# Attention and mixture of experts: a new order of loads, transposes and paddings at the entry into the expert stage

**Trace summary.** One profiled execution on the slowest core, in us unless ns is written; L12 is line 12 of the kernel. 1 busy time (PEld: TensorE's weight loads), 2 busy tenths in 40 slices (PEclk: granted clock), 3 DMA queues, 4 the chain that ended last, 5 costly groups with the idle time before them and its releaser, 6 DMA issues.

```text
span 603.6 us, 14323 instructions
## 1 busy us (share of the span) xinstructions
PE 545.9 (90%) x3900; PEld 417.5 (69%) x3901; DVE 465.8 (77%) x1277; ACT 285.0 (47%) x521; POOL 183.4 (30%) x162
## 2 busy tenths in 40 slices
PE   6999999587774779999999999999999999998992
PEld 5777777477673647676677777777777777775771
DVE  6899996889999687867767786867777786866671
ACT  3999899355364233333433343433343343433340
POOL 4000000007777672232242322323242322324222
PEclk9999999876766779999999999999999999999898
DMA  8957722767874875535644353534444353424110
GB/s 300 406 213 294 277 92 82 245 196 241 293 245 173 248 212 107 113 70 87 75 70 74 70 87 72 84 72 76 83 70 76 70 83 53 73 47 72 26 29 0
DMA packets 69514, 79.31 MB, mean 131 GB/s; under 512 B 43872, under 2 KB 55904, under 8 KB 67296
## 3 DMA queue, kind: packets, MB, share of 16 engines
q1 hardware_dynamic: 56176, 61.47, 34.1%
q0 software_dynamic: 13296, 17.32, 16.8%
HBM read 41.26 MB, written 29.11 MB: 117 GB/s over the span
## 4 chain that ended last, share of the span: by engine, by line
PE 71%; DVE 15%; DMA 5%; issue 4%; SPq 2%; ACT 1%; DVEq 0%; ACTq 0%; POOL 0%; POOLq 0%
PE ps L1596 28%; PE ps L1617 17%; PE ps L1619 8%; PE ps L1438 5%; PE ps L1446 5%; PE ps L1456 5%; DMA zin<-zsplit 3%; DVE bn_st L828 2%; PE ps L1418 2%; DVE x L1157 2%; DVE ps L1143 1%; DVE newton L783 1%; SPq L445 1%; DMA rows_by_expert<-pad_rows 1%; DVE wts L783 1%
## 5 line engine op out<-in xcount | busy, mean ns | idle before, releaser
L1596 PE MATMUL ps<-zin,w_split 128*128 128x256 f16 (+1 forms) x1872 | 202.6, 268 | 12.5 <-DMA zin<-zsplit 12.1
L1596 PEld LDWEIGHTS ps<-zin,w_split 128*128 x1872 | 174.3, 100 | 37.1 <-issue 15.0
L564 POOL DMA_INDIRECT out<-wkv_sb,meta x71 | 110.6, 1558 | 264.0 <-ACT wkv_sb L750 251.0
L1617 PE MATMUL ps<-w_split,hhi 128*128 x568 | 170.9, 379 | 2.1 <-DVE yv L1280 1.3
L729 ACT ACTIVATE hhi<-hx 128x512 f16<-128x512 f32 (+1 forms) x156 | 91.5, 592 | 130.7 <-DVE hx L1292 130.2
L1292 DVE SCALAR_TENSOR_TENSOR hx<-ps,l_scale,b_scaled 128x512 f32<-128x512 f32 (+1 forms) x156 | 106.2, 699 | 19.1 <-PE ps L1596 10.8
L1619 PE MATMUL ps<-w_split,hlo 128*128 x568 | 113.0, 273 | 0.0
L545 POOL DMA_INDIRECT rows_by_expert<-rows,idx x64 | 66.0, 1031 | 146.8 <-ACT rows L670 124.5
L1299 DVE SCALAR_TENSOR_TENSOR hlo<-hx,hhi 128x512 f16<-128x512 f32 (+1 forms) x156 | 99.6, 638 | 6.4 <-ACT hhi L729 0.2
L1619 PEld LDWEIGHTS ps<-w_split,hlo 128*128 128x128 f16 x568 | 55.6, 98 | 61.0
L750 ACT ACTIVATE wkv_sb<-yv,meta 128x256 f32<-128x256 f32 x71 | 36.1, 508 | 108.4 <-DVE yv L1280 104.8
(11 more groups left out here) (189 smaller groups left out, 554.5 us busy)
## 6 DMA issues: line engine op xcount, KB each, us to landing
w_split<-w SPq DMA_DIRECT2D x14, 1024.0 KB, 8.8
rin<-rows_by_expert SPq DMA_DIRECT2D x32, 272.0 KB, 2.7
x_ring<-x SPq DMA_DIRECT2D x16, 512.0 KB, 4.7
q_transposed<-qt_ring SPq DMA_DIRECT2D x8, 512.0 KB, 3.0
qt_ring<-q_transposed SPq DMA_DIRECT2D x8, 512.0 KB, 5.5
out<-x SPq DMA_DIRECT2D x8, 512.0 KB, 6.6
rows_by_expert<-pad_rows SPq DMA_DIRECT2D x9, 272.0 KB, 10.8
w_stage<-w SPq DMA_DIRECT2D x2, 1024.0 KB, 7.4
```

Source lines behind the costliest of these rows:

```text
L564: g.indirect_dma_start(out=out, out_offset=bass.IndirectOffsetOnAxis(ap=meta[:, u, h, E:E + 1], axis=0), in_=y[:, u % 2, h], in_offset=Non ...
L1596: ins = t.matmul(ps[:, k, h * TS:h * TS + W], w, zin[:, u % 2, zz, 0:W], start=(n == 0), stop=(n == 3 * CC - 1))
L1617: t.matmul(ps[:, 4 + h], hhi[u % 2][:, c, h * P:(h + 1) * P], both, start=(c == 0), stop=False)
```

**Old kernel.**

| | before |
|---|---|
| time, median of 3 runs | 604.03 us (603.2 to 605.41) |
| the profiled execution's time, its span | 605.33 us, 603.6 us |
| TensorE products busy | 545.9 us, 90% |
| VectorE busy | 465.8 us, 77% |
| ScalarE busy | 285.0 us, 47% |
| GpSimd busy | 183.4 us, 30% |
| share of TensorE's products (lines 1596, 1617, 1619) in the chain that ended last | 28%, 17%, 8% |
| idle time of TensorE ahead of L1596 products | 12.5 us, of it 12.1 us until DMAs of `zin` |

**Reference program.**

```python
x = x + attention(layernorm(x), Wq, bq, Wk, bk, Wv, bv)      # Q, K = elu + 1, float32
# the second half, on xf = layernorm(x) as (T, D)
gate_probs = softmax(xf @ gate_w.T)
topk_scores, topk_idx = top_k(gate_probs, 2)
topk_scores = topk_scores / sum(topk_scores)
combine[t, topk_idx] = topk_scores
h = relu(einsum('td,ehd->teh', xf, w1) + b1)
expert_out = einsum('teh,edh->ted', h, w2) + b2
x = x + einsum('ted,te->td', expert_out, combine)
```

**Patch.** On SyncE, the first four tiles are loaded together, where the first two were; the load of `b2_sb` moves from ahead of the third load to behind the transposes of tiles 0 and 1; in each slot the transposes of tile k-3 come ahead of the load of tile k; and the paddings run after slots 5, 6 and 7 (three, three, two), where they ran after slots 4 to 7 (two each). ScalarE's half of the split of tile 2 moves to slot 1. VectorE's half for tile 0 moves into the pass of the last attention group, for tile 2 ahead of the last gate pass. TensorE runs ten products of 512 columns with unused results ahead of layer 1 of tile 0, where it ran two, and waits there also for a count of gate steps.

```diff
--- before.py
+++ after.py
@@ -413,15 +413,11 @@
                 for k in range(BACK):
                     sp.wait_ge(scattered[k], SCATTERS * len(range(k, FIRST_GROUPS, BACK)))
                 sp.wait_ge(num_psum, GT * NG)
-                for k in range(2):
+                for k in range(RING):
                     load_rows(0, k)
 
             def load_rows(i, u):
                 j = RING * i + u
-                if early(i, 1) and u == 2:
-                    sp.wait_ge(logit_psum, NG)
-                    sp.wait_ge(wlo, NW - 1)
-                    sp.dma_start(b2_sb[:].rearrange("p e c -> p (e c)"), b2.partition_broadcast(P)).then_inc(b2_in, 16)
                 r = sp.value_load(tile_row[0:1, dyn(j)], min_val=0, max_val=E * CAP)
                 if not early(i, 1):
 
@@ -468,6 +464,9 @@
 
             for k in range(2):
                 turn_rows(0, k)
+            sp.wait_ge(logit_psum, NG)
+            sp.wait_ge(wlo, NW - 1)
+            sp.dma_start(b2_sb[:].rearrange("p e c -> p (e c)"), b2.partition_broadcast(P)).then_inc(b2_in, 16)
 
             def padding(experts):
                 sp.wait_ge(tab_steps, 1)
@@ -488,10 +487,13 @@
                 padding(range(6, E))
                 others()
 
-            staged(sp, NT, [(lambda i, u: None if early(RING * i + u, 2) else load_rows(i, u), 0), (turn_later, 3)],
-                   turn=RING, alike=PAIRS, head=FIRST,
-                   then={4: lambda: padding(range(2)), 5: lambda: padding(range(2, 4)),
-                         6: lambda: padding(range(4, 6)), 7: last_padding})
+            def load_later(i, u):
+                if not early(RING * i + u, RING):
+                    load_rows(i, u)
+
+
+            staged(sp, NT, [(turn_later, 3), (load_later, 0)], turn=RING, alike=PAIRS, head=FIRST,
+                   then={5: lambda: padding(range(3)), 6: lambda: padding(range(3, 6)), 7: last_padding})
 
 
         @block.gpsimd
@@ -752,7 +754,7 @@
 
             def split_once(i, u):
 
-                if not early(RING * i + u, 2):
+                if not early(RING * i + u, 3):
                     split_hi(i, u)
 
             def singles(tiles):
@@ -762,7 +764,7 @@
 
             act.wait_ge(first_tables, 1)
             staged(act, NT, [(split_once, 0), (hi_part, 1), (meta_copy, 0), (weigh, 2)],
-                   turn=RING, alike=PAIRS, second=[(hi_part, 1), (meta_copy, 0)], head=FIRST,
+                   turn=RING, alike=PAIRS, second=[(lambda i, u: split_hi(0, 2), 0), (hi_part, 1), (meta_copy, 0)], head=FIRST,
                    then={FIRST - 3: lambda: singles(range(2)), FIRST - 2: lambda: singles(range(2, 4)),
                          FIRST - 1: lambda: singles(range(4, SINGLES))})
 
@@ -1047,6 +1049,13 @@
                 elif k == 6:
                     hs(v.tensor_tensor, b1s[:], b1_sb[:], hscale[:].unsqueeze(2).broadcast_to([P, E, HC]), ALU.mult)
 
+            def split_lo(i, u):
+                j = RING * i + u
+                H = halves(j)
+                dve.wait_ge(zhi, j + 1)
+                v.tensor_tensor(zsplit[:, u % 2, 0:H, C:2 * C], rin[:, u, 0:H, 0:C].bitcast(F32),
+                                zsplit[:, u % 2, 0:H, 0:C], ALU.subtract).then_inc(zlo, 1)
+
 
             def first_step(k):
                 past, total = singles_past[:, 0:FIRST], sums[:, 0, 0:FIRST]
@@ -1127,6 +1136,8 @@
                         if k == 0:
                             dve.wait_ge(wscale, NB)
                         scale_step(k)
+                        if k == 16:
+                            split_lo(0, 0)
                     if not attend:
                         first_hidden(k)
 
@@ -1251,6 +1262,7 @@
 
                 split_lo(0, 1)
                 low_half(NW - 1)
+                split_lo(0, 2)
                 slot2(NG // 2, 0, attend=False)
                 tail_table(0)
 
@@ -1358,12 +1370,9 @@
                 lo_part(3)
                 beside(7)
 
-            def split_lo(i, u):
-                j = RING * i + u
-                H = halves(j)
-                dve.wait_ge(zhi, j + 1)
-                v.tensor_tensor(zsplit[:, u % 2, 0:H, C:2 * C], rin[:, u, 0:H, 0:C].bitcast(F32),
-                                zsplit[:, u % 2, 0:H, 0:C], ALU.subtract).then_inc(zlo, 1)
+            def split_later(i, u):
+                if not early(RING * i + u, 3):
+                    split_lo(i, u)
 
             def result(i, u):
                 e = expert_of(dve, "dve", RING * i + u)
@@ -1376,7 +1385,7 @@
                 for j in tiles:
                     expert_of(dve, "dve", PAIRS + j)
 
-            staged(dve, NT, [(split_lo, 0), (hidden, 1), (result, 2)], turn=RING, alike=PAIRS, head=FIRST,
+            staged(dve, NT, [(split_later, 0), (hidden, 1), (result, 2)], turn=RING, alike=PAIRS, head=FIRST,
                    second=[(lambda i, u: None, 0)],
                    then={0: last_row_numbers, FIRST - 3: lambda: singles(range(2)),
                          FIRST - 2: lambda: singles(range(2, 4)), FIRST - 1: lambda: singles(range(4, SINGLES))})
@@ -1581,8 +1590,9 @@
                 W = halves(j) * P
                 e = expert_of(pe, "pe", j)
                 if early(j, 1):
-                    keep_warm(warm, 4, 2)
+                    keep_warm(warm, 4, 10)
                     pe.wait_ge(wlo, NW - 1)
+                    pe.wait_ge(gate_steps, GS * (NG - 1))
                 pe.wait_ge(turned[u % 2], turns(i, u))
                 for k in range(4):
                     if not early(j, 1):
```

**Forecast.** The prediction took TensorE to bound the kernel from 199.84 us on; 6.6 + 0.9 + 1.3 + 0.6 - 0.7 - 0.5 = 8.2 us off 604.0 gave 595.8 us, range 592.5 to 600.5.

**Effect.** The edit hardly moved the run time (+0.22%).

| | before | after |
|---|---|---|
| time, median of 20 runs each | 603.56 us (602.15 to 605.41) | 604.88 us (603.51 to 606.84) |
| ratio to before, 95% interval | | 1.0022 [1.0011, 1.0032] |
| the profiled execution's time, its span | 605.33, 603.6 us | 606.84, 605.1 us |
| TensorE products busy | 545.9 us | 547.6 us |
| VectorE busy | 465.8 us | 465.9 us |

The forecast of 595.8 us was wrong by 9 us: the change brings nothing, and measured 0.2% slower. The line of layer 1 on the page after is the first sign that something did move (busy us, mean ns, then idle before and its releaser). The second is what now waits ahead of layer 2.

A forecast was written before the change was run, and what follows sets the result against it.

The forecast's parts named there:

- TensorE carries that to the end: From 199.84 us TensorE bounds the kernel almost without a gap, so the summed 8.2 us reach the end: 595.8 us.
- the removed wait: Ahead of the third tile's layer 1, TensorE's 3.8 us idle goes, with 2.8 us of slow products behind it: 6.6 us.
- let VectorE keep 0.5 us of it: VectorE, nearly full from 203 to 218 us, may keep 0.5 us of the whole gain.
- the way to a slower kernel: Entry to expert stage: crowded queues, three paddings delay fourth or sixth tile's transposes, 4 us gap, 2.8 us clock: 607; slower 0.05.
- The first tile: Its low-half subtraction at 194.76 us moves ahead of the last seven small steps of that VectorE pass: 0.9 us gained.
- two more loads: Ahead of the last store, four loads in place of two cost some 0.7 us of SyncE and queue time.
- The ten products ahead of layer 1: Ahead of the first tile's layer 1, ten instead of two products should hold the clock: 1.3 us gained.
- The sixth tile: Its gap at 256.06 us should close as the load now stands behind its transposes: 0.6 us gained.

**Why the forecast of 8 us was wrong.**

**What was right.** The forecast said that TensorE stood idle for 3.8 us ahead of the third tile, that the products behind the gap ran slowly (8.19 us instead of 5.41), and that the new order of transposes and paddings would end both. It did: after the change these products follow at once and take 5.40 us.

**The step that failed: "TensorE carries that to the end".** The forecast took the removed wait for the whole limit, added its length and that of the slow products, 6.6 us, to the gain, and let VectorE keep 0.5 us of it. But VectorE was nearly as close a limit as TensorE. Counted from the last residual add of the attention part, the changed kernel led by 4.4 us when the third tile's products ended, and by nothing at the start of the fifth tile (57.57 us against 57.52). After the change, from the first hidden value of the second tile to that of the fifth, VectorE's three slots took 12.4, 12.3 and 11.1 us, where two layers of one tile take TensorE 10.4 us. Windows over just these slots in the trace after (busy us of PE, PEld, DVE, ACT, POOL):

```profile
216.42:228.84 12.42, 11.94 (x90) 8.55 (x89) 9.99 (x29) 4.25 (x9) 9.74 (x9) 1.00 0.44 159
228.84:241.12 12.28, 10.28 (x70) 7.39 (x69) 9.68 (x26) 4.25 (x9) 3.47 (x3) 0.86 0.58 135
241.12:252.22 11.10, 11.10 (x87) 8.22 (x85) 8.98 (x21) 4.25 (x9) 2.96 (x2) 1.00 0.74 125
```

VectorE is busy for only 8.98 to 9.99 us of each, which looks like room. The rest is not: 1.2 us in each slot it waits for ScalarE's half of the next tile's split, and ScalarE stands there behind VectorE's own result of an earlier tile. Busy time and this round trip together are 11.2, 10.9 and 10.2 us, and with small waits, for which the profile shows no releaser, each slot is longer than TensorE's 10.4 us. The round trip in the first slot after the change, in brackets (start us, us, what):

```profile
227.97 0.69 DVE L1056 TENSOR_TENSOR zsplit<-rin,zsplit 128x512 f16<-128x512 f32 x1 [1.20 <-ACT zsplit L692]
```

Before the change the same three slots took 37.6 us, of which VectorE waited 2.6 us for products (1.2 ahead of hidden values, 1.4 ahead of a result). The windows over them and the three waits, in the trace before:

```profile
212.58:225.18 12.60, 8.77 (x49) 5.52 (x48) 9.98 (x29) 4.25 (x9) 9.91 (x9) 0.80 0.79 228
225.18:239.09 13.91, 13.91 (x106) 10.61 (x104) 9.82 (x25) 4.25 (x9) 3.30 (x3) 0.94 0.48 112
239.09:250.15 11.06, 11.06 (x88) 8.38 (x86) 8.98 (x20) 4.25 (x9) 2.95 (x2) 1.00 0.56 100
```

```profile
226.63 0.75 DVE L1292 SCALAR_TENSOR_TENSOR hx<-ps,l_scale,b_scaled 128x512 f32<-128x512 f32 x1 [0.64 <-PE ps L1596]
...
234.75 0.48 DVE L1277 SCALAR_TENSOR_TENSOR yv<-ps,y_scale,b_sb 128x256 f32<-128x256 f32 x1 [1.41 <-PE ps L1619]
...
239.09 0.75 DVE L1292 SCALAR_TENSOR_TENSOR hx<-ps,l_scale,b_scaled 128x512 f32<-128x512 f32 x1 [0.54 <-PE ps L1596]
```

That, and not 6.6 us, was about all that earlier products could give in these slots; they came down to 35.8 us, 1.8 less. In the trace of the kernel before with a longer opening run the slots took 36.6 us with 1.8 us of such waits, so even this amount differs from one execution to the next. TensorE's saved wait came back as 2.0 us of idle time ahead of the fourth tile, 1.7 us of slower products behind it (7.08 us instead of 5.40) and 0.5 us ahead of layer 2 of the second tile.

Three runs show it. With the fourth tile's split moved ahead of the first tile's results (603.06 us, 0.9985 of the kernel before, interval 0.996 to 1.001), the gap ahead of the fourth tile went and one of 1.9 us stood ahead of the fifth, with the paddings unchanged. A gap ahead of the fourth tile was what the forecast named as the way to a slower kernel. It came, but the three paddings in a row, its stated cause, did not make it. With part of VectorE's work in the second to fourth tile left out, the change was worth 3.9 us (600.71 us with it, 604.57 without), and the same cut without the change was worth nothing (1.0010 of the kernel before, interval 0.9993 to 1.0027). So the main cause of the outcome is that VectorE's chain of hidden values, table steps, results and splits sets the start of the sixth tile, 68.7 us after the last residual add as before the change.

The Trainium skill, page "Perfetto Trace Analysis", section "Optimization Strategies" under "Optimizing DMA Performance", advises, where TensorE idles, to improve the engines that block its path. Here the trace adds that the engine named by the wait (a DMA of transposes, both times) was the last link, and that the blocking engine changed once the first block was gone.

**The first tile: forecast 0.9 us earlier, with 0.7 us set against it for two more loads; measured 1.6 us later.** VectorE's half of its split did come earlier (6.3 us after the last residual add instead of 7.4), and the transposes were issued as much earlier. But they landed later. With four loads ahead, their issue took 7.11 us for four instead of 5.35, and the first tile began 14.1 us after the add. With the change but only two loads ahead it began at 12.5 us, although the transposes were again issued 1.2 us earlier than in the kernel before, which also begins at 12.5. So the data ahead of the transposes, not the split, sets their landing. The two further loads carry 2 x 272 KB; at the 329 GB/s of the stretch from 198 to 200 us of the trace after the change, that is 1.7 us (an estimate), near the 1.6 us between the two starts. The earlier split, a term of 0.9 us, brought nothing even with two loads, and the 0.7 us set aside for the loads was less than half of their cost. This late start, and 96 products of the first two tiles that took 0.8 us longer (13.1 us against 12.3), pushed VectorE's chain back as well: the first hidden value came 17.0 us after the add instead of 15.5, that of the second tile 27.6 instead of 25.3. That ate the 1.8 us that the slots had given.

The Trainium skill, page "DMA: Bandwidth & Descriptors", section "Queues, rings and completion order", says that on each DMA engine the descriptors of one ring are consumed in the order of the ring. The loads, the store and the transposes are all SyncE's, and the starts here agree with that: with two loads ahead the transposes were issued 1.2 us earlier, and the first tile began at the same time.

**The ten products ahead of layer 1: forecast 1.3 us, measured nothing.** They ran from 196.39 to 199.84 us, and the granted clock fell to 0.50 while they ran. TensorE was then idle for 3.07 us until the transposes landed, and layer 1 began at 0.50. With a longer opening run, the ten ran at the high clock (2.32 us for all), a gap of 4.25 us followed in which the clock fell, and layer 1 again began at 0.50. With the fourth tile's split moved, the clock was back at its high level in the gap of 2.85 us, and fell within 0.7 us of the start of layer 1. Windows of the trace after the change, then of that last kernel (PE, PEld, DVE, ACT and POOL busy; the granted clock is the third number from the end):

```profile
196.00:198.00 2.00, 2.00 (x12) 1.10 (x12) 1.94 (x8) 1.91 (x4) 1.70 (x2) 0.85 0.92 285
198.00:200.00 2.00, 1.83 (x5) 0.38 (x3) 1.73 (x1) 0.37 (x3) 1.70 (x2) 0.50 1.21 329
```

```profile
200.00:202.00 2.00, 0.70 (x7) 0.60 (x8) 0.19 (x1) 0.63 (x1) 1.42 (x2) 0.98 1.03 268
202.00:204.00 2.00, 2.00 (x12) 1.44 (x10) 1.19 (x5) 0.00 (x0) 1.46 (x2) 0.50 0.93 214
```

The 96 products of the first two tiles took 12.3 to 13.6 us in three traces with two products ahead and 12.4 to 13.2 us in four traces with ten; a fifth, with two loads ahead, has further gaps among them.

The Trainium skill, page "TensorE: Matmul & The Clock Gate", Part 1, calls the number of slow products at the start of a kernel run-variable. Here, in the middle of a kernel, the same holds: the spread of 1.3 us is among kernels with the same code there.

**The sixth tile: forecast 0.6 us, measured 0.1.** Its gap was 0.62 us before and 0.52 after. What held its transposes changed behind the same name: before, a load that waits until the last padding has landed; after, VectorE's split at 251.32 us. In the two other traces without the change there was no gap at this place, so part of the term was an event of one execution.

**What stays open.** The part from the last residual add to the end took 416.3 us both before and after, while the medians of 20 runs differ by 1.3 us, and the interval of their ratio (1.0011 to 1.0032) is clear of 1. A slow clock between 10 and 20 us goes with the 1.5 us by which the profiled execution after the change was late, but other kernels with this opening did not show it. With a longer opening both kernels measured the same (603.78 and 603.66 us, twelve runs each, which leaves room for a difference of 1 us). Whether the 0.2% comes from the entry into the expert stage is neither shown nor excluded.

**What to carry to other kernels.**

Before adding a removed wait to the gain, work out how long each other engine's slot is with its round trips included, and how much of that slot is spent waiting for the engine that gets faster: here 2.6 us over three tiles, and the gain could not be much more. An engine that is busy for 80% of its slots, as VectorE is here, can still have no room left where it waits in each slot for an answer to its own earlier work. The two loads put ahead of an urgent transfer on the same queue cost about the time of their bytes here, and the split brought forward gained nothing, as its transfer stood behind loads and a store.

**What the runs showed of the hardware.**

- Ten products ahead of layer 1 did not keep the clock up. In the trace after the change it fell to 0.50 while they ran; in two others (gaps of 2.85 and 2.79 us behind the ten) it stood at 1.00 in the gap and fell within 0.7 us of the start of layer 1.
- A fall of the clock does not go by the length of the gap alone: behind a gap of 2.00 us ahead of the fourth tile 48 products took 7.08 us, behind one of 2.60 us at the same place, in the kernel with two loads ahead, 5.41 us.
- The transposes of the first two tiles landed by the traffic ahead of them: the four took 5.3 us to issue behind two loads and 6.2 to 7.2 us behind four, and layer 1 of the first tile began 12.5 and 14.1 us after the last residual add.
- The same opening code was granted clock 1.00 in one execution and 0.83 in another between 10 and 20 us; at the last residual add the second was 1.5 us later.
